# Fold and routing of a product-key expert layer in four quarters instead of two halves, on centred tokens

## The edit

The 16 blocks of columns are reordered on the host so that one quarter holds both sides of two heads. The stage `experts` now gets statistics, scale, fold and first routing quarter by quarter. The second moments are taken about the mean (in `mix`), so the statistics need no second reduction per block; the mean is taken off the transposed tokens (`copy_turned`), so the constant row hangs on `beta` and the keys alone and is formed ahead of the statistics. The staged data are spread over three ring buffers, the attention output buffer, `x2`, `xn` and `yo`; two quarters of the weights and the last quarter's other data are loaded at the start of `experts`. Groups 0 and 1 of tile 0 are worked off between the quarters. Later tiles are routed by quarters, and the positions of `similar` between the groups change.

```diff
@@ mix @@
-            act.activation(cov[:, 0, P:D], cp[0][:, P:D], ACT.Copy, scale=2.0)
...
+            act.wait_ge(mean_full, 1)
+            act.activation(mean_x, tp[0][:], ACT.Copy).then_inc(mean_made, 1)
+            for a in range(DC):
+                act.wait_ge(cov_made, a + 1)
+                act.activation(tri[a][:, 0:P], tri[a][:, 0:P], ACT.Copy, scale=0.5)
...
+            for a in range(DC):
+                vec.scalar_tensor_tensor(out=tri[a], in0=mean_x[:, a * P:D], scalar=mean_n[:, a:a + 1],
+                                         in1=cp[a][:, a * P:D], op0=ALU.mult, op1=ALU.add).then_inc(cov_made, 1)
@@ experts @@
-        SIM_AT = {0: (1, 1, 1), 3: (2, 0, 0), 5: (2, 0, 1), 7: (2, 1, 0)}
-        TURN_AT = 2
+        FIRST = 2
+        FIRST_SIM = {2: (1, 1), 3: (1, 2), 4: (1, 3), 5: (2, 0), 6: (2, 1), 7: (2, 2)}
+        FIRST_PARTS = {2: (0, 1), 3: (2, 3), 4: (4,), 5: (5,), 6: (6,), 7: (7,)}
+        SIM_AT = {0: (1, 3), 2: (2, 0), 4: (2, 1), 6: (2, 2)}
+        def turn_at(t):
+            return 4 if t == 0 else 1
@@ gpsimd @@
+                    if t == 0 and g == 2:
+                        pool.wait_ge(w_full, 2 * DC)
+                    if t == 0 and g == 3:
+                        pool.wait_ge(w_full, 3 * DC)
+                        pool.wait_ge(const_made, NQ)
-                    if g % HH == 0:
-                        pool.wait_ge(routed, t * 2 + g // HH + 1)
+                    if g % QH == 0:
+                        pool.wait_ge(routed, t * NQ + g // QH + 1)
@@ tensor @@
-            for k in range(HQC):
-                squares(0, k)
...
-            for k in range(HQC):
-                squares(1, k)
...
+            squares(0); squares(1); turn(0); squares(2); squares(3)
+            for q in range(3):
+                constants(q)
+            squares(4); fold_weights(0); similar(0, 0)
+            squares(5); squares(6); squares(7); constants(3); squares(8)
+            fold_weights(1); similar(0, 1)
+            squares(9); squares(10); squares(11); squares(12)
+            fold_weights(2); similar(0, 2)
+            group(0, 0, 0)
+            squares(13); squares(14); squares(15)
+            group(0, 0, 1)
+            fold_weights(3); similar(0, 3)
+            turn(1); similar(1, 0)
@@ scalar @@
+                for d in range(DC):
+                    last = act.activation(xt[:, d * P:(d + 1) * P], tp[:, d * P:(d + 1) * P], ACT.Identity,
+                                          bias=mean_neg[:, d:d + 1])
...
+            spread(0); ...; keep_weights(0); first_weights(0)
+            spread(1); high_constants(3); keep_weights(1); first_weights(1)
+            spread(2); keep_weights(2); group(0, 0); first_weights(2)
+            spread(3); group(0, 1); keep_weights(3); ...; first_weights(3)
@@ vector @@
-                    chain.mark(vec.tensor_tensor_reduce(junk[k % 2], w_turned[half][:, k, :], mean_x, 1.0, 0.0,
-                                                        ALU.mult, ALU.add, mean_q[:, k:k + 1]))
+            def work(t, u, g, chain, parts=(), before=False):
+                dots(t, u, g, chain)
+                gelu_argument(t, u, g, chain)
+                for part in parts:
+                    route_part(t + 1, 1 - u, part, chain)
+                    if part == PH - 1:
+                        slot_weights(t + 1, 1 - u, chain)
+                coefficients(t, g, chain)
+            def route_part(t, u, g, chain):
+                q, part = divmod(g, 2)
+                if part == 0:
+                    side_tops(t, q, chain)
+                    side_places(t, q, chain)
+                if part == 1:
+                    pair_tops(t, q, chain)
+                    numbers(u, q, chain)
...
+            for c in range(4):
+                statistics(c)
+            affine(0, chain)
+            ...
+            first_route(0)
+            statistics 5 to 7; affine(1, chain); low_constants(3); statistics(8)
+            first_route(1)
+            statistics 9 to 11; affine(2, chain); statistics(12)
+            work(0, 0, 0, chain)
+            first_route(2)
+            statistics 13 to 15; affine(3, chain)
+            work(0, 0, 1, chain)
+            first_route(3)
```

More of the change, by code:

```diff
@@ L816, in _, with staging, triangle, mix @@
             take_output(NHEAD - 1, chain)
-def staging(ring_all):
+def staging(ring_all, ao):
     def flat(g):
         return ring_all[:, g, :, :].rearrange("p k e -> p (k e)")
[L824 to L837, removed]
+    w_key = ao[:].rearrange("p n q d -> p (n q d)").rearrange("p (s a n) -> p s a n", s=4, a=DC)
+    places = ((2, 0), (2, 2560), (3, 0))
+    w_turned = [flat(g)[:, o:o + 2048].rearrange("p (k i) -> p k i", k=QC // 4) for g, o in places]
+    keys = [flat(g)[:, o + 2048:o + 2560].rearrange("p (k n) -> p k n", k=QC // 4) for g, o in places]
+    keys_shift = [flat(3)[:, 2560 + s * 512:3072 + s * 512].rearrange("p (k n) -> p k n", k=QC // 4) for s in range(4)]
+    const_hi = flat(3)[:, 4608:5120]
+    return w_key, w_turned, keys, keys_shift, const_hi
+def triangle(cov):
+    at = [0, 512, 896, 1152]
+    return [cov[:, at[a]:at[a] + D - a * P] for a in range(DC)]
+def mix(nc, x, w_proj, f_wq, f_wqt, keys_t, ident_in, ao, rinv, ring_all, norm, cov, mean_neg, x2_d):
     with ExitStack() as ctx:
@@ L911, in store_rows, with stage, stage_weights @@
                 sp.dma_start(x2_d[t * P:(t + 1) * P, :], x2[t % NB]).then_inc(rows_out[t % NB], 16)
[L913 to L921, removed]
+            def stage(s):
+                here = slice(4 * s, 4 * s + 4)
+                sp.dma_start(w_turned[s], f_wqt[:, here, :]).then_inc(staged, 16)
+                sp.dma_start(keys[s], keys_t[:, here, :]).then_inc(staged, 16)
+            def stage_weights(s):
+                sp.wait_ge(at_made, QT)
+                sp.dma_start(w_key[:, s, :, :],
+                             f_wq.rearrange("(a p) e -> p a e", p=P)[:, :, s * D:(s + 1) * D]).then_inc(staged, 16)
             sp.dma_start(ident[:], ident_in).then_inc(ident_here, 16)
@@ L926, in _ @@
                 load_x(t)
-            stage(0)
-            stage(1)
+            for s in range(3):
+                stage(s)
             for t in range(NT):
                 store_rows(t)
+                if t in (QT, QT + 1):
+                    stage_weights(t - QT)
                 if t + XB < NT:
                     load_x(t + XB)
-            sp.wait_ge(staged, 16 * 12)
+            sp.wait_ge(staged, 16 * 8)
             for u in range(NB):
@@ L1020, in _ @@
             pe.wait_ge(sums_done, NT)
-            pe.matmul(tp[0][:], ones[:], sums, start=True, stop=True).then_inc(mean_full, 1)
+            pe.matmul(tp[0][:], ones[:], sums, start=True, stop=True)
+            for a in range(DC):
+                last = pe.matmul(tp[1][:, a:a + 1], sums[:, a * P:(a + 1) * P], ones[:, 0:1], start=True, stop=True)
+            last.then_inc(mean_full, 1)
         @block.scalar
@@ L1097, in _, with experts @@
                 normalize(t)
+            vec.wait_ge(mean_full, 1)
+            chain.link(vec.tensor_scalar(mean_n[:], tp[1][:, 0:DC], -float(B * TQ), None, ALU.mult))
+            vec.tensor_scalar(mean_neg[:], tp[1][:, 0:DC], -1.0, None, ALU.mult)
+            vec.wait_ge(mean_made, 1)
             vec.wait_ge(cov_done, NT)
[L1099 to L1106, removed]
+            for a in range(DC):
+                vec.scalar_tensor_tensor(out=tri[a], in0=mean_x[:, a * P:D], scalar=mean_n[:, a:a + 1],
+                                         in1=cp[a][:, a * P:D], op0=ALU.mult, op1=ALU.add).then_inc(cov_made, 1)
+def experts(nc, table, f_wq, f_wqt, keys_t, gamma_t, beta_t, ident_in, ao, ring_all, norm, cov, mean_neg, x2_d, out):
     with ExitStack() as ctx:
@@ L1113, in experts @@
         RG = 4
[L1114 to L1116 removed]
+        NQ = 4
+        QH = PH // NQ
+        QK = QC // NQ
+        QS = QH * TOPK
         ident = sb("ident", [P, P])
@@ L1121, in experts @@
         XB, NB = 4, 3
[L1122 to L1128, removed]
+        w_key, w_turned, keys, keys_shift, const_hi = staging(ring_all, ao)
+        tri = triangle(cov)
+        w_nat = [w_key[:, s, :, :].rearrange("p a (k e) -> p a k e", k=QK) for s in range(NQ)]
+        square = sb("square", [P, QK])
+        var = sb("var", [P, QK])
+        gain = sb("gain", [P, QK])
+        rstd = sb("rstd", [P, QK])
+        keys_gain = sb("keys_gain", [P, QK, NKEY])
         ones = sb("ones", [P, P])
         pick_row = sb("pick_row", [P, P])
-        const_hi = sb("const_hi", [P, D])
         const = sb("const", [P, 2, D])
@@ L1136, in experts @@
         yo = sb("yo", [P, D])
+        turned = [[w_turned[q][:, k, :] for k in range(QK)] for q in range(NQ - 1)] + \
+            [[x2[2][:], x2[3][:], xn[1][:], xn[2][:]]]
+        keys = keys + [yo[:].rearrange("p (k n) -> p k n", k=QK)]
         ring = [ring_all[:, g, :, :] for g in range(RG)]
@@ L1159, in experts @@
```

(244 more changed lines are left out.)

252 lines of the change are left out of this document (109 added, 143 removed).

## What the kernel has to compute

```python
x = x + xattn(layernorm(x), ctx)                     # 16 heads, 2048 keys each
xn = layernorm(x)
q = einsum('bnd,de->bne', xn, w_q)                   # e = 2 sides * 8 heads * 128
q = (q - mean(q, (0, 1))) * rsqrt(var(q, (0, 1)) + 1e-5) * bn_gamma + bn_beta
sim = einsum('pbnhd,hkpd->pbnhk', q.reshape(b, n, 2, 8, 128).transpose(2, 0, 1, 3, 4), keys)
sx, ix = top_k(sim[0], 8);  sy, iy = top_k(sim[1], 8)
scores, pk = top_k((sx[..., :, None] + sy[..., None, :]).reshape(b, n, 8, 64), 8)
indices = take_along_axis((ix[..., :, None] * 128 + iy[..., None, :]).reshape(b, n, 8, 64), pk, -1)
h = gelu(einsum('bnd,bnhkd->bnhk', xn, down_embed[indices]))
out = x + einsum('bnhk,bnhkd->bnd', softmax(scores) * h, up_embed[indices])
```

## Baseline

| | |
|---|---|
| median of three runs | 2737.4 us |
| profiled execution: its own time / its span | 2738.4 / 2736.6 us |
| busy: TensorE, VectorE, ScalarE, GpSimd | 2522.2, 1873.7, 968.7, 1702.5 us |
| rows gathered | 536.94 MB, 1024 gathers, 960 ns each to issue |
| `mix` ends, `experts` begins | 1301.2 us |
| last gather issued | 2709.0 us |

### Its profile

How to read it: one execution, slowest core, us unless ns; L and a number is a source line. 1 busy time by engine, 2 the same in 40 slices (tenths; PEclk the granted TensorE clock), 3 DMA queues, 4 the chain that set the end, 5 groups by cost and what they waited for, 6 DMA issues and landing times.

```text
span 2736.6 us, 37210 instructions
## 1 busy us (share of the span) xinstructions
PE 2522.2 (92%) x12650; PEld 1369.1 (50%) x12650; DVE 1873.7 (68%) x5684; ACT 968.7 (35%) x1878; POOL 1702.5 (62%) x1379
## 2 busy tenths in 40 slices
PE   7997999999999999989879998998989989988977
PEld 6885555555555555558544343333433433433333
DVE  4333777777777777725567777777777777777775
ACT  3221455555555555542022222222222222222222
POOL 1110566666666666666147777777777777777774
PEclk9997899999999999999899999999999999999999
DMA  6555021121211212042169999999999999999997
GB/s 208 175 161 136 19 54 37 44 47 37 54 37 37 54 37 51 6 177 102 45 250 386 419 419 419 410 412 414 403 418 411 414 413 405 415 412 412 398 419 289
DMA packets 195497, 647.02 MB, mean 236 GB/s; under 512 B 24600, under 2 KB 26136, under 8 KB 191704
## 3 DMA queue, kind: packets, MB, share of 16 engines
q0 software_dynamic: 147456, 536.94, 48.7%
q1 hardware_dynamic: 47856, 107.77, 13.5%
HBM read 610.48 MB, written 34.13 MB: 236 GB/s over the span
## 4 chain that ended last, share of the span: by engine, by line
PE 17%; POOL 14%; DVE 7%; DMA 7%; issue 6%; ACT 0%; POOLq 0%; DVEq 0%
POOL ring_all L1270 14%; PE ex_acc L1345 12%; DMA ring_all<-table,ex_idx 7%; DVE ring_all L1615 3%; PE ex_sim L1332 3%; PE ex_sim L1282 1%; DVE ex_pick L1574 1%; DVE ex_hot L1583 0%; DVE ex_hot L1580 0%; DVE ex_sel L1585 0%; PE ex_zp L1282 0%; PE ex_acc L1299 0%; PE ex_sim L1299 0%; PE ex_sim L1329 0%; ACT ex_diag L1432 0%
## 5 line engine op out<-in xcount | busy, mean ns | idle before, releaser
L1270 POOL DMA_INDIRECT ring_all<-table,ex_idx x1024 | 982.7, 960 | 400.3 <-issue 330.5
L1345 PE MATMUL ex_acc<-ring_all,ex_diag 128*128 128x512 f32 x2048 | 955.0, 624 | 137.9 <-ACT ex_diag L1432 137.9
L1615 DVE CUSTOM_DVE_ANT_0 ring_all<-ring_all,ex_xn 128x512 f32<-128x512 f32 x1024 | 642.0, 690 | 286.4 <-DMA ring_all<-table,ex_idx 285.8
L571 POOL TENSOR_TENSOR at_pc<-at_pf 128x1024 f32<-128x1024 f32 x256 | 609.3, 2380 | 324.0 <-ACT at_pf L722 323.9
L737 DVE TENSOR_REDUCE at_mpart<-at_m_ps 128x1 f32<-128x512 f32 x978 | 611.5, 683 | 221.8 <-PE at_m_ps L595 217.6
L1345 PEld LDWEIGHTS ex_acc<-ring_all,ex_diag 128*128 128x128 f32 x2048 | 407.3, 201 | 667.9 <-issue 618.0
L722 ACT ACTIVATE at_pf<-at_s_ps 128x1024 f32<-128x1024 f32 x512 | 496.4, 1021 | 449.7 <-PE at_s_ps L623 449.7
L1432 ACT ACTIVATE ex_diag<-ex_ident,ex_coef 128x128 f32<-128x128 f32 x1024 | 313.1, 388 | 298.5 <-DVE ex_coef L1636 288.0
L595 PE MATMUL at_m_ps<-at_ka,at_qa 100*128 100x512 f32 x978 | 378.5, 432 | 5.8 <-DVE at_mpart L742 1.5
L623 PE MATMUL at_s_ps<-at_qa,at_ka 102*128 102x512 f32 x1024 | 320.3, 399 | 0.3 <-ACT at_pf L722 0.2
L644 PE MATMUL at_o_ps<-at_pf,at_vs 128*32 128x256 f32 x4096 | 267.4, 384 | 0.0
(11 more groups left out here) (181 smaller groups left out, 1894.1 us busy)
## 6 DMA issues: line engine op xcount, KB each, us to landing
at_ka<-ka_d SPq DMA_DIRECT2D x96, 256.0 KB
ring_all<-table,ex_idx POOLq DMA_INDIRECT x1024, 6.4
at_qa<-qa_d SPq DMA_DIRECT2D x96, 128.0 KB
ao<-ctx_t SPq DMA_DIRECT2D x8, 1024.0 KB, 7.6
ka_d<-pj_hi SPq DMA_DIRECT2D x32, 256.0 KB, 3.0
ka_d<-pj_lo SPq DMA_DIRECT2D x32, 256.0 KB, 3.6
ao<-x SPq DMA_DIRECT2D x4, 1024.0 KB, 6.9
qa_d<-pj_hi SPq DMA_DIRECT2D x16, 256.0 KB, 2.0
```

What stands on the lines that cost most here:

```text
L571: pool.tensor_tensor(pc[m % PC][:], pf[2 * m % PB][:], pf[(2 * m + 1) % PB][:], ALU.add).then_inc(pair_made, 1)
L1270: pool.indirect_dma_start(ring[g % RG][:, k, :], None, table, bass.IndirectOffsetOnAxis(ap=idx[t % 2][:, n:n + 1], axis=0),).then_inc(rows ...
L1345: last = pe.matmul(acc[u][:], diag[g % 2][k][:], ring[g % RG][:, k, D:EW], start=(g == 0 and k == 0), stop=(g == PH - 1 and k == TOPK - 1))
L1615: chain.mark(vec.tensor_tensor_reduce(down, down, xn[t % NB][:], 1.0, 0.0, ALU.mult, ALU.add, hid[g % 2][:, k:k + 1]))
```

## On the chip

New time over old: 1.0135, so slower.

The changed kernel takes 2774.1 us (median of four runs, 2773.4 to 2775.2) against 2737.5 us: ratio 1.0135, 95% interval 1.0117 to 1.0152. It is 36.6 us slower. The profiled execution has a span of 2772.0 us.

The account below looks back on a forecast made before the run. The prediction took the gathers, through their issue queue, to bound the kernel from about 1443 us to 2709 us. Net 0 from the start and 16 us from the stream gave 2737.4 - 16 = 2721 us, range 2696 to 2742.

Parts of the forecast that it names:

- the sum: Whole kernel: 2737.4 us less 16 us from the gather stream, net 0 from its start, giving 2721 us.
- First gather at about 1334, 25 us sooner.: Start of the gather stream: first gather at about 1334 us instead of 1359.65, despite some 2.5 us more in `mix`.
- Most of that doesn't last: Tile 0's gather groups: 5, 6 and 7 held up some 14, 24 and 8 us; lead about 5 us by group 11.
- the start, which was put at 0: Start of the gather stream: the 25 us lead is mostly lost again, net about 0.
- the stream, which was put at 16: Gather stream after its start: fewer breaks from waits for TensorE, 16 us saved.
- take most of that back: ScalarE at the stream's start: square root, exponential and tanh table switches use up most of the remaining 5 us lead.
- At most 45 us, I expect a third: GpSimd's waits for TensorE in the stream: at most 45 us recoverable over 1250 us, about 16 us expected.
- The way to the other side: Line before group 2's buffer longer: stream starts 20 us later, 10 us return, 2747 us; slower by over 0.2%: 0.18.

## Review

### Why the prediction was wrong

Forecast were 2721 us and a faster kernel; it takes 2774.1 us, 36.6 us more than before.

**The main cause was not in the sum at all.** The sum took the gathered rows at the rate of before and counted only the start of the stream and the breaks in it. The step that failed is this term, what a row costs the DMA engines, left unchanged without a reason. The change allocates two tensors ahead of the four ring buffers. That moves the buffers' start from a multiple of 256 bytes of a partition to 32 bytes past one, and the gathered 4 KB rows then cost the DMA engines more: the best rate falls from 419 to 409 GB/s, at the same busy share, and from group 11 (counted from 0) to the last gather the stream takes 1237.8 us instead of 1205.9. With 224 unused bytes put between, so that the buffers begin at a multiple of 256 again, the changed kernel (from here on: the aligned kernel) took 2740.8 us, and its stream 1207.4: 31 to 33 of the 37 us come with this address. The kernel before with nothing but 32 unused bytes ahead of its buffers took 2771.6 us, 1.0135 times its time, which is the ratio of the whole change; with 64 bytes it took 2767.2 us. The Trainium skill, in "DMA: Bandwidth & Descriptors", section "How a descriptor splits into AXI transactions", says that each transaction of a descriptor must start at a multiple of 256 bytes, so that a descriptor which starts off one first fetches unused bytes from the boundary below, and these cost beats. It speaks of reading, and here the written side is off. Carried over to it, that page's count gives an estimate: a 4096-byte row 32 bytes off takes 129 beats of 32 bytes for 128, or 0.8% more, and one 64 bytes off takes 130, or 1.6%. The direction agrees with these runs and so does the part that a multiple of 64 is not enough; the size does not, since both offsets gave the same 409 for 419 GB/s, 2.4%, and the measurement decides.

**"First gather at about 1334, 25 us sooner."** It came at 1333.6 us, 26 us sooner. The path that was counted up to it held: the squares, a quarter's fold, one `similar` (TensorE's products of a tile's tokens with a quarter of the folded keys) and a short route.

**"Most of that doesn't last": gather groups 5, 6 and 7 held up by 14, 24 and 8 us, net 0 at group 11.** They waited 12.9, 27.4 and 11.0 us, and group 11 began at 1502.6 us against 1503.1 us. The numbers of this step came close, and so did the cause named, the line ahead of group 2's buffer. What the step took as given was the order on VectorE, where the routing of the next tile stands between a group's dot products and its coefficients. With the buffers aligned and the coefficients of groups 2 to 5 of the first tile formed ahead of the routing, the kernel took 2725.4 us, 15 us less than aligned alone and 12 us less than the kernel before (ratio 0.9957). That is near the 2721 us forecast, by another way: the gain comes from the start, which was put at 0, and none from the stream, which was put at 16. That the two totals are near each other is chance. That table switches on ScalarE "take most of that back" was not shown: there are seven loads of 1.28 us between 1300 and 1500 us where there was one, but no run took them away.

**"At most 45 us, I expect a third" from GpSimd's waits.** This failed on two counts. The profile's waits for TensorE include the 0.30 us that stand ahead of every gather in any case: 48 waits of 0.30 us are 14 of the 36.1 us. Counted above that floor, the kernel before lost 23.4 us at group starts from group 11 to the end, not 45, and the aligned kernel 19.2. In the 1000 us from 1600 on the waits did fall, from 36.1 to 20.5 us, but the rate went only from 412 to 413 GB/s. The gathers took a little longer to issue: over their usual 0.94 us they lost 21.0 us before and 27.4 us in the aligned kernel, from group 11 on. So the stream took 1207.4 us, and 1205.9 before. The waits of the queue were not worth their length here. The DMA engines stood at a share of 1.02 in both, and where only the rows' cost to them was changed, by 32 unused bytes in the kernel before, the stream grew by 30.5 us: with the shifted ring the limit is on their side. With the aligned ring the gathers' own 1.24 us apiece would allow some 423 GB/s, just above the 419 reached, and the two limits were not told apart.

**What is left.** The aligned kernel is 5.2 us slower than before (ratio 1.0019). The two profiled executions differ by 2.5 us: group 11 begins 1.9 us sooner, the stream takes 1.5 us more, and 3.0 us more stand behind the last gather, 30.5 for 27.6. These 3.0 us are the last group's matmuls. First the aligned kernel, then before: the group, then the window over it, with the granted clock as the third number from the end.

```profile
2725.88 10.09 PE L1393 MATMUL ex_acc<-ring_all,ex_diag 128*128 128x512 f32 x16 [2.96 <-ACT ex_diag L1497]
```

```profile
2725.88:2735.97 10.09, 10.09 (x16) 4.01 (x16) 0.00 (x0) 1.90 (x7) 0.00 (x0) 0.70 0.00 0
```

```profile
2726.35 7.10 PE L1345 MATMUL ex_acc<-ring_all,ex_diag 128*128 128x512 f32 x16 [1.29 <-ACT ex_diag L1432]
```

```profile
2726.35:2733.45 7.10, 7.10 (x16) 2.93 (x16) 0.00 (x0) 1.90 (x7) 0.00 (x0) 1.00 0.00 1
```

The granted clock was 0.70 over the one and 1.00 over the other: TensorE ran most of the last group at 1.2 GHz and not at 2.4. The idle time ahead is not what separates them, as the four groups before the last in the aligned kernel each took 7.1 us behind 2.9 to 3.4 us of waiting, at a granted clock of 1.00. In the kernel before, the lower clock fell on the group before the last, which took 8.8 us. Why the clock falls where it does stays open, and so does the rest of the 5.2 us.

**The way to the other side** that was named (the stream starts 20 us later, 2747 us) is not what happened: the stream started on time and ran slower.

### What to carry to other kernels

Read the allocations of a diff too: a tensor of 16 bytes declared ahead of a large DMA destination moved its start off a multiple of 256 bytes and cost 31 to 33 us in 2774. Where a stage is bound by the DMA engines, compare GB/s at full share first; if it differs between two kernels with the same bytes, look at the packets before looking at the engines' waits. Slower rows alone raised the waits for TensorE from 36.1 to 63.1 us. In a ring of buffers, put what frees a buffer ahead of work that prepares the next tile while the ring is starved, and count the waits of a queue only above the gap that it always has.

### What the runs showed of the hardware

- Gathers of 4 KB rows into a destination 32 or 64 bytes past a multiple of 256 ran at 409 GB/s in their best slices, those at a multiple of 256 at 419; the time of a packet went from 159 ns for nearly all to a spread of 159 to 168 ns.
- The busy share of the DMA engines read 1.03 at 419 and at 409 GB/s (the same 80 us of the kernel before and of that kernel 32 bytes off), and 1.02 over the 1000 us at 412 and at 402: the share does not tell a slow full queue from a fast one.
- Sixteen 128x512 matmuls took 7.1 us at a granted clock of 1.00 and 10.1 us at one of 0.70, behind nearly the same wait.
